# Another prologue of cross attention in a gated block on eight cores: projections interleaved, zero matmuls between the rounds, two steps taken out of the tail

**Profiler page.** One profiled execution on the slowest core, in us unless ns is written; L12 is line 12 of the kernel. 1 busy time (PEld: TensorE's weight loads), 2 busy tenths in 40 slices (PEclk: granted clock), 3 DMA queues, 4 the chain that ended last, 5 costly groups with the idle time before them and its releaser, 6 DMA issues.

```text
span 301.1 us, 11255 instructions; the slowest of 8 cores (291.8 to 301.1 us)
## 1 busy us (share of the span) xinstructions
PE 240.9 (80%) x4880; PEld 151.0 (50%) x4880; DVE 205.1 (68%) x416; ACT 182.1 (60%) x352; POOL 135.0 (45%) x114
## 2 busy tenths in 40 slices
PE   6758986986896985787979787796976988877895
PEld 2535442444873461653646545365353665535663
DVE  1497627987559659758788584965858767578624
ACT  1545435775476577576875864766567675683364
POOL 4330474997107803917619381391542708172000
PEclk9985579999588799999999999998799997996699
DMA  5994000000500112005220602206022000310000
GB/s 148 342 337 166 2 1 0 3 4 3 211 2 2 35 41 74 2 13 202 74 75 4 211 2 74 75 2 213 2 72 76 2 4 2 111 38 2 4 2 13
DMA packets 7184, 19.95 MB, mean 66 GB/s; under 512 B 1696, under 2 KB 2784, under 8 KB 7008
## 3 DMA queue, kind: packets, MB, share of 16 engines
q1 hardware_dynamic: 6848, 19.07, 19.5%
q10 hardware_dynamic: 288, 0.17, 0.2%
HBM read 19.14 MB, written 0.10 MB: 64 GB/s over the span
## 4 chain that ended last, share of the span: by engine, by line
PE 52%; DVE 18%; ACT 11%; issue 10%; POOL 5%; DMA 2%; POOLq 1%; DVEq 0%; ACTq 0%
PE ps L733 12%; PE ps L801 6%; PE ps L750 6%; PE ps L823 5%; PE ps L859 5%; PE ps L774 4%; ACT qkT L1034 3%; DVE xmax L1143 3%; POOL by_cos L562 3%; PE ps L667 2%; POOL by_sin L571 2%; DVE raw L1303 2%; DVE row_sum L1289 2%; DMA in_a<-pack_a 2%; PE ps L766 2%
## 5 line engine op out<-in xcount | busy, mean ns | idle before, releaser
L562 POOL TENSOR_TENSOR by_cos<-raw,rot_cos 128x512 f32<-128x512 f32 x41 | 51.9, 1279 | 105.7 <-ACT raw L995 105.7
L733 PE MATMUL ps<-w_qkv,xs 128*32 128x512 f32 (+1 forms) x656 | 66.8, 519 | 13.8 <-DVE xs L1347 6.8
L571 POOL TENSOR_TENSOR by_sin<-by_sin,by_cos 128x512 f32<-128x512 f32 x41 | 51.8, 1277 | 5.9 <-DVE by_sin L1259 4.1
L995 ACT COPY raw<-ps 128x512 f32<-128x512 f32 x41 | 23.9, 584 | 22.6 <-PE ps L733 22.5
L733 PEld LDWEIGHTS ps<-w_qkv,xs 128*32 128x32 f32 x656 | 17.7, 111 | 37.7 <-issue 22.0
L1259 DVE TENSOR_TENSOR by_sin<-ps,rot_sin 128x512 f32<-128x512 f32 x41 | 27.5, 679 | 10.0 <-ACT raw L995 9.8
L1034 ACT COPY qkT<-ps 128x512 f32<-128x512 f32 x41 | 23.4, 586 | 17.2 <-PE ps L750 17.0
L1268 DVE SCALAR_TENSOR_TENSOR by_sin<-ps,by_sin 128x512 f32<-128x512 f32 x41 | 26.7, 686 | 7.2 <-ACT ps L1024 5.2
L750 PE MATMUL ps<-in_a,by_sin 128*128 128x128 f32 x164 | 26.8, 298 | 5.9 <-DVE by_sin L1268 4.3
L801 PEld LDWEIGHTS ps<-raw,v_row 32*64 32x64 f32 x1664 | 20.5, 147 | 17.3 <-DVE raw L1303 15.9
L801 PE MATMUL ps<-raw,v_row 32*64 32x64 f32 (+1 forms) x1664 | 22.2, 248 | 8.6 <-DVE raw L1303 7.7
(11 more groups left out here) (125 smaller groups left out, 386.7 us busy)
## 6 DMA issues: line engine op xcount, KB each, us to landing
w_qkv<-Wqkv SPq DMA_DIRECT2D x18, 512.0 KB, 6.0
w_o<-Wo SPq DMA_DIRECT2D x6, 512.0 KB, 3.3
in_c<-pack_c SPq DMA_DIRECT2D x1, 2048.0 KB, 13.7
w<-W SPq DMA_DIRECT2D x6, 341.0 KB, 3.0
w<-W SPq DMA_DIRECT2D x6, 192.0 KB, 3.2
in_w<-pack_w SPq DMA_DIRECT2D x1, 384.0 KB, 8.0
in_a<-pack_a SPq DMA_DIRECT2D x1, 320.0 KB, 5.7
in_w<-pack_w SPq DMA_DIRECT2D x1, 256.0 KB, 7.3
```

The source lines that it names most:

```text
L562: nc.gpsimd.tensor_tensor(by_cos[:, slot].rearrange("p (k h d) -> p k h d", k=2, d=HDIM), raw[:, slot].rearrange("p (k h d) -> p k h d", k ...
L571: nc.gpsimd.tensor_tensor(by_sin[:, slot], by_sin[:, slot], by_cos[:, slot], ALU.add).then_inc(rot_done.sem, 1)
L733: mm = nc.tensor.matmul(ps[WIN * q:WIN * q + WIN, FILL[n % 2], width * i:width * i + width], xs[:, WIN * slot:WIN * slot + WIN], weights[: ...
```

**Timings so far.**

| what | value |
|---|---|
| time, median of 3 runs | 303.06 us (302.92 to 303.22) |
| the profiled execution's own time | 302.93 us |
| its span, slowest core (core 3) | 301.1 us |
| spans of the 8 cores | 291.8 to 301.1 us |
| busy on core 3: PE, DVE, ACT, POOL | 240.9, 205.1, 182.1, 135.0 us |
| mean granted TensorE clock of core 3 | 0.902 |
| first matmul of the first layer on core 3 | 47.06 us |

**Computes.**

```python
def _L0_xattn_ref(q_in, k_in, v_in, key_padding_mask, Wq, bq, ...):
    q = (q_in @ Wq + bq).reshape(bs, q_len, h, d).transpose(0, 2, 1, 3)
    k = (k_in @ Wk + bk).reshape(bs, k_len, h, d).transpose(0, 2, 1, 3)
    v = (v_in @ Wv + bv).reshape(bs, k_len, h, d).transpose(0, 2, 1, 3)
    score = jnp.einsum('bhqd,bhkd->bhqk', q, k) / jnp.sqrt(jnp.float32(d))
    score = jnp.where(mask, jnp.float32(-1e+30), score)
    attn = jax.nn.softmax(score, axis=-1)
    out = jnp.einsum('bhqk,bhkd->bhqd', attn, v).transpose(0, 2, 1, 3).reshape(bs, q_len, DIM)
    return out @ Wo + bo
...
for i in range(DEPTH):
    x = attn_layer(shift_tokens(x), Wqkv[i], q_scale[i], k_scale[i], Wo[i]) + x
    x = ffn_layer(shift_tokens(x), ln_g[i], ln_b[i], W1[i], b1[i], W2[i], b2[i]) + x
...
x = x + jnp.tanh(g_xattn[0]) * _L0_xattn_ref(_layernorm(x, axis=-1), ctx_1024, ctx_1024, mask_BxS2_bf0, ...)
x = x + jnp.tanh(g_ffn[0]) * _L0_ffn_ref(_layernorm(x, axis=-1), ...)
```

**Modification.**

- The projections go two of queries, two of keys, two of queries, two of keys on TensorE, ScalarE and GpSimd. Query banks are reordered.
- The small constants and the mask come with `x` and the context in the first transfer. The key weights have a transfer of their own.
- 18 zero matmuls of 128x512 (`keep_warm`) stand between the transposes and between the rounds of scores. 110 matmuls of one column (`PADS`) are put ahead of four of TensorE's steps.
- The output bias, times its gate, is added to the input in a step off the tail; the tail loses the separate addition.
- ScalarE copies the shifted half of `x`, and VectorE the other half.
- The first rotary tables on GpSimd wait for the second group's maxima, not for the fourth's.

```diff
+PADS = {"turn_maxima": 42, ("fill", (0, FIRST), 2): 34, ("fill", (0, MIDDLE), 2): 16, ("turn_qk", (0, FIRST), 0): 18}
...
-        K_BANKS, Q_BANKS, V_BANK = [2, 3, 6, 7], [4, 5, 0, 1], TAIL[1]
+        K_BANKS, Q_BANKS, V_BANK = [2, 3, 6, 7], [0, 1, 4, 5], TAIL[1]
...
+        WARMED = (0, 1, 5, 7)
...
             sp.dma_start(in_w[:, 0:B_WK], pack_w[:, 0:B_WK]).then_inc(w_q_loaded, 16)
-            sp.dma_start(in_w[:, B_WK:], pack_w[:, B_WK:]).then_inc(w_x_loaded, 16)
+            sp.dma_start(in_w[:, B_WK:B_WV], pack_w[:, B_WK:B_WV]).then_inc(w_k_loaded, 16)
+            sp.dma_start(in_w[:, B_WV:], pack_w[:, B_WV:]).then_inc(w_x_loaded, 16)
+            sp.dma_start(in_b[:], pack_b).then_inc(b_loaded, 16)
...
-            pool.wait_ge(xmax_in, GROUPS)
+            pool.wait_ge(xneg_done, 2)
             table(0, 0)
             table(0, 1)
+            pool.wait_ge(xneg_done, GROUPS)
...
+            def pad(bank, name):
+                for _ in range(PADS.get(name, 0)):
+                    nc.tensor.matmul(ps[0:1, bank, 0:1], still[:, 0:1], still[:, 0:1], start=True, stop=True)
+
+            def keep_warm(bank, times=1):
+                for _ in range(times):
+                    nc.tensor.matmul(ps[:, bank, :], still[:, 0:P], still[:], start=True, stop=True)
...
             mm.then_inc(cT_mm, 1)
+            for _ in range(2):
+                keep_warm(TAIL[0])
             pe.wait_ge(xn_done, TILES)
...
             mm.then_inc(xnT_mm, 1)
+            for _ in range(2):
+                keep_warm(TAIL[0])
...
+            for m in range(0, GROUPS, 2):
+                project_queries(m)
+                project_queries(m + 1)
+                project_keys(m)
+                project_keys(m + 1)
...
-                if i == 0:
-                    pe.wait_ge(xq_out, GROUPS)
+                if i < 3:
+                    pe.wait_ge(xq_out, 4 if i == 2 else 2)
+                bank_free_for("s", i)
+                if i != 1:
+                    keep_warm(xbank("s", i), 2 if 2 <= i <= 4 else 1)
                 pe.wait_ge(xk_out, 2 if i == 1 else m + 1)
-                bank_free_for("s", i)
...
                 bank_free_for("t", i)
+                if i in WARMED:
+                    keep_warm(xbank("t", i))
                 pe.wait_ge(xmax_in, m + 1)
...
-                pe.wait_ge(xneg_done, m + 1)
                 if m == 0:
                     pe.wait_ge(xk_out, 3)
+                    pad(TAIL[0], "turn_maxima")
+                pe.wait_ge(xneg_done, m + 1)
...
+                pad(ATT[SET[0, FIRST]][0], ("fill", at, part))
                 if layer == 0:
-                    pe.wait_ge(x0_ready, 2 if slots[-1] < SLOTS // TILES else 2 * TILES)
+                    tiles = 1 if slots[-1] < SLOTS // TILES else TILES
+                    pe.wait_ge(x0_ready, tiles)
+                    pe.wait_ge(x0_shifted, tiles)
...
+            def shift_x(t):
+
+                act.wait_ge(x2T_mm, t + 1)
+                nc.scalar.copy(xs[HALF:P, P * t + 1:P * t + P + 1], ps[HALF:P, TAIL[t], 2 * P:3 * P]).then_inc(x0_shifted, 1)
...
-                link(nc.vector.tensor_tensor(x_normed[:, t, :], ps[:, TAIL[t], P:2 * P], in_b[:, B_BXO:B_END], ALU.add))
-                link(nc.vector.scalar_tensor_tensor(x2[:, t, :], x_normed[:, t, :], tgate[:, 0:1], x_in[:, t, :],
+                link(nc.vector.scalar_tensor_tensor(x2[:, t, :], ps[:, TAIL[t], P:2 * P], tgate[:, 0:1], x_in[:, t, :],
                                                     ALU.mult, ALU.add))
...
-                for rows, by in (slice(0, HALF), 0), (slice(HALF, P), 1):
-                    nc.vector.tensor_copy(xs[rows, P * t + by:P * t + P + by], ps[rows, TAIL[t], 2 * P:3 * P])\
-                        .then_inc(x0_ready, 1)
+                nc.vector.tensor_copy(xs[0:HALF, tile_cols(t)], ps[0:HALF, TAIL[t], 2 * P:3 * P]).then_inc(x0_ready, 1)
...
+            def add_bias():
+
+                dve.wait_ge(gates_done, 1)
+                bias = in_b[:, B_BXO:B_END].rearrange("p (o d) -> p o d", o=1).to_broadcast([P, TILES, DIM])
+                link(nc.vector.scalar_tensor_tensor(x_in, bias, tgate[:, 0:1], x_in, ALU.mult, ALU.add))
...
-            for m in range(GROUPS):
-                queries(m)
+            queries(0)
+            queries(1)
             keys(0)
             keys(1)
+            queries(2)
+            queries(3)
```

More of the change, by code:

```diff
@@ L48 @@
 ZEROS_LAST = {"out_project": 3, "centre": 2, "variance": 1, "gate": 4, "down": 2}
-A_X, A_C, A_ID, A_END = 0, TILES * DIM, 2 * TILES * DIM, 2 * TILES * DIM + P
+A_X, A_C, A_ID, A_SMALL = 0, TILES * DIM, 2 * TILES * DIM, 2 * TILES * DIM + P
 B_WQ, B_WK = 0, GROUPS * P
@@ L53 @@
 B_WEND = B_WXO + DIM
[L54 to L62, removed]
+S_BQ, S_BK, S_BKHIGH = 0, GROUPS, 2 * GROUPS
+S_MASK = 3 * GROUPS
+S_QLOW, S_KLOW, S_CARRY = S_MASK + 1, S_MASK + 2, S_MASK + 3
+S_GATE = S_CARRY + 1
+S_END = S_GATE + 2
+A_MASK = A_SMALL + S_END
+A_END = A_MASK + SEQ // 4
+B_BV, B_BXO, B_END = 0, DIM, 2 * DIM
 QK = 2 * HDIM
@@ L103 @@
 BY_BANK = ["shift", "exponents"]
-SECOND = ["add_second", "deviate_second", "norm_second", "turn_second", "start_second"]
+SECOND = ["add_second", "deviate_second", "norm_second", "turn_second", "start_second", "shift_second"]
 def parts(name, at):
@@ L229 @@
     "start_second": [[4.99], [], [], [], [], [], [], [], [], [], [], [], []],
+    "shift_second": [[4.99], [], [], [], [], [], [], [], [], [], [], [], []],
 }
@@ L251, in after, with build @@
         return self.per * (PLACE[self.stage][at, part] + 1)
-def build(nc, pack_a, pack_b, pack_w, pack_c, mask, Wqkv, Wo, W1, W2, columns, out):
+def build(nc, pack_a, pack_b, pack_w, pack_c, Wqkv, Wo, W1, W2, columns, out):
     with ExitStack() as stack:
@@ L267, in build @@
         in_w = sb("in_w", [P, B_WEND])
-        mask_u8 = sb("mask_u8", [P, SEQ], U8)
-        ident = in_a[:, A_ID:A_END]
+        ident = in_a[:, A_ID:A_SMALL]
         ident_bf = sb("ident_bf", [P, P], BF16)
-        carry = in_b[:, B_CARRY:B_CARRY + 1]
+        small = in_a[:, A_SMALL:A_MASK]
+        carry = small[:, S_CARRY:S_CARRY + 1]
         window_mask = sb("window_mask", [P, SLOTS, 2 * WIN], BF16)
@@ L374, in build @@
         BANKS = [sorted(att + SHARED) for att in ATT]
-        K_BANKS, Q_BANKS, V_BANK = [2, 3, 6, 7], [4, 5, 0, 1], TAIL[1]
+        K_BANKS, Q_BANKS, V_BANK = [2, 3, 6, 7], [0, 1, 4, 5], TAIL[1]
         T_Y, T_X1, T_VAR = 0, P, 2 * P
         T_NORM2, T_INV, T_RINV = 400, 440, 496
-        a_loaded, b_loaded, c_loaded, m_loaded = sem("a_loaded"), sem("b_loaded"), sem("c_loaded"), sem("m_loaded")
+        a_loaded, b_loaded, c_loaded, w_k_loaded = sem("a_loaded"), sem("b_loaded"), sem("c_loaded"), sem("w_k_loaded")
         w_q_loaded, w_x_loaded, mask_built = sem("w_q_loaded"), sem("w_x_loaded"), sem("mask_built")
@@ L407, in build @@
         lcol_loaded = [sem(f"lcol_loaded_{slot}") for slot in range(2)]
-        x0_ready, carry_x, carry_x1 = sem("x0_ready"), sem("carry_x"), sem("carry_x1")
+        x0_ready, x0_shifted, carry_x, carry_x1 = sem("x0_ready"), sem("x0_shifted"), sem("carry_x"), sem("carry_x1")
         x_ready = signal("x_ready", "new_x", 2)
@@ L522, in _, with rest_of_queries, rest_of_keys @@
             nc.gpsimd.tensor_tensor(less_mean[:], ident, mean[:], ALU.subtract).then_inc(means_set, 1)
-            for m in range(GROUPS):
+            def rest_of_queries(m):
                 pool.wait_ge(xq_high, m + 1)
-                nc.gpsimd.tensor_scalar(q_rest[:, m, :], q_high[:, m, :], in_b[:, B_QLOW:B_QLOW + 1], bq_keep[:, m:m + 1],
+                nc.gpsimd.tensor_scalar(q_rest[:, m, :], q_high[:, m, :], small[:, S_QLOW:S_QLOW + 1], bq_keep[:, m:m + 1],
                                         ALU.mult, ALU.add).then_inc(xq_rest, 1)
-            pool.wait_ge(low_mask_done, 1)
-            for m in range(GROUPS):
+            def rest_of_keys(m):
+                if m == 0:
+                    pool.wait_ge(low_mask_done, 1)
                 pool.wait_ge(xk_high, m + 1)
                 nc.gpsimd.tensor_tensor(k_rest[:, m, :], k_high[:, m, :], low_mask, ALU.mult).then_inc(xk_rest, 1)
+            for m in range(0, GROUPS, 2):
+                rest_of_queries(m)
+                rest_of_queries(m + 1)
+                rest_of_keys(m)
+                rest_of_keys(m + 1)
             def table(layer, which):
@@ L590, in _, with project_queries, project_keys @@
             mm.then_inc(xnT_mm, 1)
+            for _ in range(2):
+                keep_warm(TAIL[0])
             pe.wait_ge(w_q_loaded, 16)
             pe.wait_ge(xnT_out, 1)
-            for m in range(GROUPS):
+            def project_queries(m):
                 nc.tensor.matmul(ps[:, Q_BANKS[m], 0:SEQ], in_w[:, B_WQ + P * m:B_WQ + P * m + P], xnT, start=True, stop=True)\
                     .then_inc(xq_mm, 1)
-            pe.wait_ge(cT_out, 1)
-            pe.wait_ge(w_x_loaded, 16)
-            for m in range(GROUPS):
+            def project_keys(m):
```

(70 more changed lines are left out.)

**Forecast.** The first 47 us, overlapped by no other work, were taken as bound by query projections, VectorE's maxima and TensorE's lower clock. Gains of 7.0 us, tail included, less 1 us for added matmuls, net 6: 297.0 us, between 294.0 and 300.5.

**Effect.** Change in run time: -1.2%.

The changed kernel took 297.46 us (median of 4 runs, 297.07 to 299.19) against 303.14 us before, a ratio of 0.9875 with a 95% interval of 0.9828 to 0.9921. The quotient of the two medians, 0.981, lies outside of that interval, and on the two chips of the experiments the kernel before took 301.23 and 300.48 us; so the gain is better put at 3.8 us, what the ratio makes of 303.14, than at the 5.7 us between the medians. In some executions the cores of one die ran at a lower granted clock and took longer, and the medians in this document leave these out. The slowest core of the profiled execution is core 4 with a span of 295.6 us (301.1 before, on core 3). Averaged over the eight cores the span went from 295.6 to 292.1 us.

What follows compares the result with a forecast made beforehand.

Steps and rivals of the forecast that it cites:

- slightly larger first transfer: At the kernel's start: the first transfer grows slightly, charged at nothing.
- The step on the query projections: TensorE's query projections: zeros between transposes keep the keys' faster rate, and interleaving helps; first maximum 1.7 us sooner, near 15.1.
- if the zero matmuls hold the upper level: TensorE from 30 to 41 us: at the upper clock its work takes about half; counted as 4 us, not 5.2.
- The maxima on VectorE: Eight maxima of 1.23 us, nearly back to back to about 30 us: a faster TensorE brings only about 0.7 us.
- The shorter tail: Prologue's tail: loses one addition of 0.30 us and one copy of 0.31 us, a gain of 0.6 us.
- The 110 one-column matmuls: With the 18 wide matmuls, mostly in waits; 1 us charged together for those that delay a round.
- The forecast of 6 us for the slowest core: Whole kernel: net gain of 6 us from the prologue, with the layers after it shifted as a whole.

**Why the prediction was right in its number and wrong in its terms.**

The prediction gave 297.0 us, between 294.0 and 300.5; measured were 297.46 for 303.14 before. Time and direction held, but the sum did not: it left out the cause of the gain and counted one that was not there.

**The main cause of the gain is the first transfer.** Before, ScalarE's queue carried a broadcast of the mask and the biases beside it, and the 320 KB with x landed after 5.7 us; in the changed kernel that queue carries nothing at the start, and 361 KB landed after 3.3. The prediction charged "nothing for a slightly larger first transfer" and so missed it. With the new transfers alone in the kernel before, the first layer's first matmul came at 42.9 us on the average core, for 46.6 before and 43.2 in the changed kernel, and the kernel took 0.987 of the time before (0.978 to 0.997), as the whole change does (0.9875). With the transfers of before put back into the changed kernel it took 302.22 us, 1.004 of the time before. The Trainium skill, "DMA: Bandwidth & Descriptors", Specifications, states at least 512 B for a transfer at line rate. The trace agrees so far that up to 6.5 us the kernel before had 169 packets under 512 B and the changed one 60; but the small packets are not shown to be the reason: the mask and the biases were not tried one by one, so which of them does the harm stays open.

**The step on the query projections: right size, wrong cause.** The prediction read that eight matmuls took 3.69 us for the queries and 1.89 for the keys, and gave 1.7 us to the zeros between the transposes and to the interleaving. The first maximum came 3.6 us sooner on the average core: 2.1 of it the data's arrival, 1.5 the rest. With the zeros at the transposes cut to one column it stayed (13.0 us for 12.9), and with the transfers alone, nothing interleaved and no zeros, it was also at 12.9, the query matmuls at 1.97 us. So the 1.5 us too come from the transfers, by the clock: from 9 to 11 us the granted clock was 0.50 to 0.60 on six cores of the kernel before, and 1.00 on all eight with the transfers alone. The data now arrives while the warm-up matmuls still run. With the transfers alone the first transposes start at 5.21 us, as they end, where TensorE before had stood idle for 0.88 us and then for 1.52.

**The step that failed outright: "if the zero matmuls hold the upper level".** It was worth 4 of the 7 us. On the changed kernel's slowest core TensorE was busy 6.48 of 6.70 and 6.81 of 7.00 us between 16.3 and 30 us at a granted clock of 0.50, the lower level (1.2 GHz); the clock fell between 14.6 and 17.2 us on seven cores and at 21.2 on one. With the 14 wide zeros between the rounds cut to one column the first layer started 0.6 us sooner. The zeros cost 1.5 us among the maxima and gave back 0.6 behind them, where the upper level came back by 32 us on four of the eight cores and with one-column zeros on none before 34. The Trainium skill, "TensorE: Matmul & The Clock Gate", Part 1, says that the throttled clock is the default and that activity releases it. By that rule the zeros should have helped. The trace agrees only on those four cores from 32 us on; from 16.3 to 30 us a TensorE that the profile shows busy was granted 0.50, and the measurement decides.

**The maxima on VectorE.** The prediction gave 0.7 us to a faster TensorE there. The stretch from the first to the last maximum grew instead, from 13.2 to 15.1 us, by the zeros: with those between the rounds cut to one column it was 13.6.

**The shorter tail** was sized well: 0.6 us forecast, and from the first reciprocal to the first layer 5.2 us before and with the transfers alone, 4.5 in the changed kernel, so 0.7 us. What it brings the zeros take back: with all zero matmuls left out the first layer started at 42.1 us, with the transfers alone at 42.9, and with the whole change at 43.2.

**The 110 one-column matmuls.** The prediction counted them as a small cost. They are worth some 10 us in the other direction, but only to offset the 18 wide ones: without them the changed kernel took 307.92 us, and the part behind the prologue 259.4 us on the average core for 248.9. With all 128 left out it took 250.9 again, and 18 one-column matmuls put into the kernel before, which shift its count by the same amount, raised its later part from 249.0 to 257.4 and its time to 309.14 us. With the wrong count TensorE stops inside rows of matmuls that wait for nothing, for 1.69 and 2.30 us on core 3, the second from the moment at which a packet of instructions is fetched, the first 0.7 us after one. Such stops of over 0.6 us add up to 9.1 us on the average core of the changed kernel and to 14.2 without the 110, so they make up 5 of the 10 us; that the rest is waits of other engines behind them was not shown.

**The slowest core, and luck.** The forecast of 6 us for the slowest core came near the 5.7 between the two medians, although the mean of the cores gained 3.5 and the ratio of 0.9875 stands for 3.8. What is above that comes from which core was slowest, and how slow, in the few executions of the kernel before: in the profiled ones its part behind the prologue took 254.1 us before and 250.6 after, while the mean stayed (249.0 and 248.9). That 297.0 lay so near to 297.46 is luck in good part.

**What to carry to other kernels.**

Read the first transfer's landing in its own stretch before anything else: a small broadcast and 137 KB of constants on a second queue delayed it by over 2 us, and the late data then cost another 1.5 us in matmuls at the lower clock. When matmuls are added or taken out early in a long program, compare the part behind them with itself; if it changes by microseconds with nothing in it changed, look for stops put down to issue inside unbroken rows of matmuls, and for instruction packets at their start or up to about 2 us ahead of it. A busy TensorE is no proof of a fast one: read the granted clock of the stretch in which zero matmuls are meant to help, and take them out if the first layer, or whatever waits for the stretch, does not start sooner with them.

**What was not expected of the hardware.**

- Instructions come in packets of 16,384 bytes, one for some 250 matmuls and weight loads, and a row of matmuls can stop for up to 2.30 us for one. The fetches are there in every variant (39 or 40), and a shift of the count of matmuls and weight loads by 36 cost 8.4 us here, so where they fall matters. The Trainium skill, "Trainium Architecture — The Big Picture", The software stack, gives 64 bytes for an instruction; by that a packet of 16,384 bytes would hold 256, an estimate. The traces agree: the changed kernel has 128 matmuls and 128 weight loads more than the kernel before and 40 packets for 39, and with 128 matmuls taken out of it the later part was at 250.9 us and not at 259.4. Other periods were not tried.
- A granted clock of 1.00 at the start of a trace can be a missing record. On core 3 of the kernel before the profile gives 1.00 from 7 to 17 us, while the query matmuls took 3.69 us and the same number for the keys 1.89; that core's first record of the clock is of 13.5 us. Core 0, whose records begin at 5.5 us, reads 0.50 from 9 to 11 us and 0.68 from 11 to 13, with 3.45 us for the same eight matmuls.
- The return of the upper level differs by core with the same program: in the changed kernel it came by 32 us on four cores and after 38 on the other four, and their first layers started at 40.9 to 42.2 us and at 44.1 to 45.1.
